# A language tower on one core: who adds the position table, and who subtracts the queries' high halves

## What was changed

The position table stays fp32 and is no longer split. TensorE makes only the one-hot matmuls; VectorE, not ScalarE, takes the bank to `h_all` and adds the position table in the same instruction, placed between the second key feature and the first normalisation's statistics. GpSimd makes the low half of all four pairs of the first exponential in one instruction; VectorE's share of it goes away.

```diff
-                            pe.matmul(dst[:, k * D:(k + 1) * D], onehot[:, c, k * P:(k + 1) * P],
-                                      tab_hl[:, hl, c, :], start=(n == 0), stop=False)
-                        for hl in range(2):
-                            mm = pe.matmul(dst[:, k * D:(k + 1) * D], identh[:, :], pos_hl[:, hl, k, :],
-                                           start=False, stop=(hl == 1))
+                            mm = pe.matmul(dst[:, k * D:(k + 1) * D], onehot[:, c, k * P:(k + 1) * P],
+                                           tab_hl[:, hl, c, :], start=(n == 0), stop=(n == 3))
                     mm.then_inc(sem("embed_mm"), 1)
...
                     after(pe, "qf_lo0", s + 1)
-                    after(pe, "qf_lo0b", s + 1)
...
-                A(pos_hl[:, 0, k], bank2[k][:, 0:D], ACT.Copy).then_inc(sem("pos_hi"), 1)
+                A(pos_tab[:, k], bank2[k][:, 0:D], ACT.Copy).then_inc(sem("pos_out"), 1)
...
-                s = t
-                if live(s, B):
-                    after(act, "embed_mm", s + 1)
-                    A(h_all[:, ds(t * (NT * D), NT * D)], bank_of(u, "embed")[:, :], ACT.Copy, scale=1.0 / TABLE_UP
-                      ).then_inc(sem("h0"), 1)
...
-            for k in range(NT):
-                dve.wait_ge(sem("pos_hi"), k + 1)
-                link(TT(pos_hl[:, 1, k], bank2[k][:, 0:D], pos_hl[:, 0, k], ALU.subtract))
...
                     features(1, kfeat[u], "kexp", "kfeat", s)
                 s = t
                 if live(s, B):
+                    if isinstance(t, int) and t == 0:
+                        dve.wait_ge(sem("pos_out"), NT)
+                    after(dve, "embed_mm", s + 1)
+                    STT(out=h_all[:, ds(t * (NT * D), NT * D)], in0=bank_of(u, "embed")[:, :], scalar=1.0 / TABLE_UP,
+                        in1=pos_tab.rearrange("p k d -> p (k d)"), op0=ALU.mult, op1=ALU.add).then_inc(sem("h0"), 1)
+                s = t
+                if live(s, B):
                     dve.wait_ge(sem("setup_done"), 1)
                     after(dve, "h0", s + 1)
...
-                s = t - 2
-                if live(s, B):
-                    after(dve, "qf_hi", 2 * s + 1)
-                    after(dve, "attn_mm", 2 * s)
-                    TT(qf[1][:, 0:2, :], feat[2][:, 0:2, :], qf[0][:, 0:2, :], ALU.subtract).then_inc(sem("qf_lo0"), 1)
...
-                    pool.tensor_tensor(qf[1][:, 2:4, :], feat[2][:, 2:4, :], qf[0][:, 2:4, :], ALU.subtract
-                                       ).then_inc(sem("qf_lo0b"), 1)
+                    pool.tensor_tensor(qf[1][:, 0:4, :], feat[2], qf[0][:, 0:4, :], ALU.subtract
+                                       ).then_inc(sem("qf_lo0"), 1)
```

More of the change, by code:

```diff
@@ L142, in language_tower @@
         small = sb("small", [P, 64], F32)
-        identh = sb("identh", [P, P], F16)
-        pos_hl = sb("pos_hl", [P, 2, NT, D], F16)
+        pos_tab = sb("pos_tab", [P, NT, D], F32)
         tab_hl = sb("tab_hl", [P, 2, 2, D], F16)
@@ L803, in query_exp @@
                     after(act, f"qf_lo{k}", s)
-                    if k == 0:
-                        after(act, "qf_lo0b", s)
                     A(feat[2 + k].rearrange("p a n -> p (a n)"), bank2[k][:, :], ACT.Exp, bias=cols[:, 5:6]
@@ L901, in hidden_act @@
                     after(act, "qf_lo0", B)
-                    after(act, "qf_lo0b", B)
                     after(act, "qf_lo1", B)
@@ L1044, in _ @@
             link(TT(wv, wv, small[:, SUM:SUM + 2].unsqueeze(2).to_broadcast([P, 2, 5]), ALU.mult))
-            TS(small[:, COEF + 5:COEF + 6], small[:, CW:CW + 1], TABLE_UP, None, ALU.mult)
-            named(TS(small[:, COEF:COEF + 5], small[:, SW:SW + 5], small[:, CW + 3:CW + 4], 0.1 * TABLE_UP, ALU.mult, ALU.mult),
+            TS(small[:, COEF + 5:COEF + 6], small[:, CW:CW + 1], 1.0, None, ALU.mult)
+            named(TS(small[:, COEF:COEF + 5], small[:, SW:SW + 5], small[:, CW + 3:CW + 4], 0.1, ALU.mult, ALU.mult),
                   "parts")
@@ L1087, in _ @@
             dve.wait_ge(sem("ident_in"), 16)
-            link(dve.tensor_copy(identh[:, :], ident[:, :]))
             link(dve.memset(mhalf[:, :], -0.5))
```

## The computation

```python
# embedding: everything that depends on the token, plus sines of the position
out = cw[0] * adaptive + cw[1] * precedence + cw[2] * hierarchy + cw[3] * multiscale + cw[4] * symbol
# adaptive and multiscale depend on the position alone: one table of 256 x 256 for all sequences
h = out
# attention, on the normalised h
q_f = elu(einsum('bhnd,hdf->bhnf', q, proj)) + 1.0
k_f = elu(einsum('bhnd,hdf->bhnf', k, proj)) + 1.0
kv = einsum('bhnf,bhnd->bhfd', k_f, v)
attn = einsum('bhnf,bhfd->bhnd', q_f, kv) / (einsum('bhnf,bhf->bhn', q_f, sum_n(k_f)) + 1e-8)
```

## Baseline

| what | value |
|---|---|
| time, median of 3 runs | 555.9 us (554.78 to 557.31) |
| the profiled execution's own time | 553.39 us |
| its span | 551.6 us |
| granted TensorE clock, mean of the span | 0.964 |
| busy share: TensorE, VectorE, ScalarE, GpSimd | 86%, 85%, 72%, 51% |
| busy in the 40 us from 170 us on: TensorE, VectorE, ScalarE, GpSimd | 39.76, 37.36, 34.31, 34.27 us |
| one step of the full attention pipeline (from one L1573 to the next, 199.61 to 212.34 us) | 12.73 us |

### One profiled run, no edit

One profiled execution on the slowest core, in us unless ns is written; L12 is line 12 of the kernel. 1 busy time (PEld: TensorE's weight loads), 2 busy tenths in 40 slices (PEclk: granted clock), 3 DMA queues, 4 the chain that ended last, 5 costly groups with the idle time before them and its releaser, 6 DMA issues.

```text
span 551.6 us, 15666 instructions
## 1 busy us (share of the span) xinstructions
PE 477.0 (86%) x5975; PEld 383.3 (69%) x5980; DVE 467.9 (85%) x995; ACT 395.1 (72%) x619; POOL 281.1 (51%) x338
## 2 busy tenths in 40 slices
PE   0658999999999999979888999999999648886786
PEld 0546778888888888768777888988898523332443
DVE  4765899999999989876667999998888849999897
ACT  3757888888887888858455678785676458884993
POOL 3013487788888888878362534453543323440000
PEclk9979999999999999979999999999999959999799
DMA  5330001001001100000051000100000000000134
GB/s 197 109 104 21 24 19 30 25 23 23 19 19 19 57 0 1 2 22 21 2 181 46 21 20 20 40 20 20 21 20 2 0 2 0 0 0 2 38 116 152
DMA packets 17459, 20.12 MB, mean 36 GB/s; under 512 B 2389, under 2 KB 14466, under 8 KB 17410
## 3 DMA queue, kind: packets, MB, share of 16 engines
q1 hardware_dynamic: 16690, 19.39, 10.9%
q10 hardware_dynamic: 720, 0.07, 0.1%
HBM read 11.05 MB, written 4.21 MB: 28 GB/s over the span
## 4 chain that ended last, share of the span: by engine, by line
PE 21%; issue 12%; DVE 8%; POOL 5%; ACT 2%; DMA 1%; SPq 1%; DVEq 0%; POOLq 0%; ACTq 0%
PE bank L427 20%; POOL hid_w L1609 2%; POOL hid_w L1613 1%; DMA work<-x_all 1%; DVE x_all L1474 1%; ACT hid_w L999 1%; PE bank L630 1%; DVE x_all L1461 1%; DVE work L1297 1%; SPq L337 1%; DVE stats L1322 1%; DVE work L1315 1%; POOL rstd L1528 1%; ACT x_all L999 0%; DVE stats L1304 0%
## 5 line engine op out<-in xcount | busy, mean ns | idle before, releaser
L1179 DVE SCALAR_TENSOR_TENSOR work<-work,bank 128x1024 f32<-128x1024 f32 x64 | 76.5, 1216 | 18.6 <-ACT work L806 15.8
L427 PE MATMUL bank<-work,hid_w 128*128 128x256 f16 x768 | 86.5, 273 | 2.4 <-DVE work L1365 1.5
L911 ACT ACTIVATE work<-bank,b_c 128x256 f32<-128x256 f32 x128 | 52.4, 468 | 50.0 <-PE bank L427 49.9
L427 PE MATMUL bank<-hid_w,work 128*128 128x256 f16 x768 | 86.3, 273 | 0.0
L427 PEld LDWEIGHTS bank<-work,hid_w 128*128 128x128 f16 x768 | 74.8, 98 | 12.1 <-DVE work L1365 2.5
L427 PEld LDWEIGHTS bank<-hid_w,work 128*128 128x128 f16 x768 | 75.1, 98 | 8.6
L1528 POOL TENSOR_TENSOR rstd<-veps,mhalf 128x2 f32<-128x2 f32 x64 | 54.7, 855 | 38.8 <-DVE veps L1329 18.6
L806 ACT ACTIVATE work<-bank,cols 128x1024 f32<-128x1024 f32 x32 | 33.9, 1110 | 32.8 <-PE bank L553 32.8
L1297 DVE TENSOR_TENSOR work<-work 128x1024 f16<-128x1024 f32 x32 | 47.5, 1485 | 9.5 <-ACT work L916 9.4
L1600 POOL TENSOR_TENSOR work<-work,b_r 128x512 f32<-128x512 f32 x16 | 21.3, 1331 | 61.4 <-DVE work L1376 61.4
L427 PE MATMUL bank<-work,wqkv_hl 128*128 128x256 f16 x384 | 48.0, 276 | 0.5 <-DVE work L1200 0.5
(11 more groups left out here) (220 smaller groups left out, 1145.8 us busy)
## 6 DMA issues: line engine op xcount, KB each, us to landing
work<-x_all SPq DMA_DIRECT2D x16, 256.0 KB, 2.3
out_h<-x_all SPq DMA_DIRECT2D x7, 512.0 KB, 2.9
tokb<-in_x SPq DMA_DIRECT2D x16, 128.0 KB
tokb<-in_x SPq DMA_DIRECT2D x16, 122.0 KB
x_all<-in_w1T SPq DMA_DIRECT2D x1, 1024.0 KB, 11.3
x_all<-in_w2T SPq DMA_DIRECT2D x1, 1024.0 KB, 13.3
h_all<-in_wqkvT SPq DMA_DIRECT2D x1, 768.0 KB, 9.2
work<-in_w_down SPq DMA_DIRECT2D x1, 704.0 KB, 7.1
```

What stands on the lines that cost most here:

```text
L427: mm = pe.matmul(dst, lhs[a], rhs[b], start=first and n == 0, stop=last and n == 2)
L911: A(hid[k][:, g, :], bank2[k][:, g * S:(g + 1) * S], ACT.Gelu, scale=1.0 / WEIGHT_UP, bias=b1_c[:, c:c + 1]).then_inc(sem("gelu"), 1)
L1179: STT(out=f, in0=f, scalar=1.0, in1=bank2[k][:, :], op0=ALU.min, op1=ALU.max).then_inc(sem(name), 1)
```

## Measured

Change in run time: +0.98%.

| | before | after |
|---|---|---|
| time, median of 9 runs each | 554.95 us | 559.33 us |
| ratio | | 1.0098 (95% interval 1.0077 to 1.012): slower by 1.0% |
| the profiled execution's own span | 551.6 us | 557.0 us |
| one full step of the attention pipeline, mean of nine | 12.73 us | 13.11 us |
| busy TensorE, VectorE, ScalarE, GpSimd | 477.0, 467.9, 395.1, 281.1 us | 474.5, 467.6, 389.0, 295.8 us |

The account below looks back on a forecast made before the run. No single engine but a loop of TensorE, ScalarE and VectorE was taken to bound the step; about 12 steps at 0.05 to 0.1 us (-0.9), hand-over +0.2, fill -0.3: about -1 us, 554.9 us, range 550.5 to 558.5.

Parts of the forecast that it names:

- Fewer position matmuls: Full attention step: two pairs of position matmuls fewer on TensorE, about 0.43 us of work, gain 0.05 to 0.1 us.
- the key chain: Full step: key features, exponentials, VectorE's two key feature instructions, then query features; ends at 204.00, TensorE goes on at 204.21.
- TensorE alone sets the pace: Rival for the attention steps: 16 steps gain 0.43 us each, 549.0 us; any gain over 0.5% got chance 0.30.
- GpSimd's idle: Full step, before L1573: 1.17 us of idle cover the 0.98 us by which GpSimd's instruction grows (1.15 to 2.13).
- The 0.80 us that VectorE idled before the query features: Full step: idle behind the normalised attention output barely absorbs VectorE's new 0.68 us; transposes may come 0.1 us later, mostly hidden.
- The hand-over to the next layer: Between layers: GpSimd's idle is shorter there, so its longer instruction adds 0.2 us.
- the fill: Pipeline fill: shorter embeddings at a lower clock give back 0.3 us; first statistics come about half a microsecond later.
- The way to the other side: Rival, 12 full steps: attention output outlasts the idle, loop 0.25 us later each, 3 us, 558.9 us; slower got 0.18.

Follow-up runs that it names:

- the embedding's part alone: Kernel after with the low-half subtraction given back (VectorE pairs 0 and 1, GpSimd 2 and 3): 560.19 us against 553.5, ratio 1.0127.

## Afterwards

### Why the prediction was wrong

The forecast was 554.9 us, no change beyond half a per cent, with 550.5 to 558.5 as its range; measured were 559.33 us against 554.95.

**The main cause.** VectorE's new instruction (0.68 us) stands ahead of the first normalisation's statistics. GpSimd, which needs their aggregate, now waits 0.53 us and starts its gamma multiply 0.58 us later, counted from the start of the query features' matmuls. The multiply therefore begins together with VectorE's one-hot compares and no longer 0.61 us ahead of them. A compare stands still while that multiply runs, so the pair takes 1.65 us and not 1.08; the low half of the attention output behind it, and TensorE's output product behind that, come later, in every step. With the compares replaced by memsets, and all else of the change kept, the step fell from 13.11 to 12.67 us and the time to 552.8 us, against 553.19 for the kernel before in the same session. With the compares cut to 8 of their 256 columns the pair still took 1.39 us, and the step 12.85 us. With the new instruction left out the step was 12.63 us, with the rest of the change left out (the subtraction given back to VectorE) 13.23 us.

**Fewer position matmuls were to give 0.05 to 0.1 us a step, since the key chain ends at the same time as TensorE's own work.** Right: with ScalarE copying the bank and no positions added the step was 12.63 us, 0.11 less than before. In the kernel after, the way from the key features' to the query features' matmuls is 5.00 us against 5.15. That TensorE alone sets the pace, which would have given 0.43 us, is refuted.

**GpSimd's idle was to cover the 0.98 us of its longer subtraction.** Right: with that part alone the kernel took 553.13 us against 553.19, ratio 1.000 (0.9982 to 1.0018).

**The 0.80 us that VectorE idled before the query features were to take up the new instruction, barely.** This is the step that failed. For the query features it holds: they start 2.26 us after their matmuls began, 2.25 before. The transposes of the attention output come 0.19 us later, not 0.1, of which 0.08 us is left at the output product in the run with memsets (5.36 against 5.28 us after the query features' matmuls). But idle time was counted as if VectorE's own list were all that moved. GpSimd's start moved with the statistics, and with it the place where the two engines meet; the sum had no term for that. The sum of a step, in us, by the start of the output product after the query features': +0.08 by the later attention output, +0.43 by the held compares (5.79 against 5.36), and on the rest of the loop -0.15 and -0.02: +0.34, where two neighbouring steps show 13.07 against 12.73 us. The means of nine steps give +0.08, +0.46, -0.15 and -0.02: +0.37, against 13.11 less 12.73.

**The hand-over to the next layer was to cost 0.2 us by GpSimd's longer subtraction, the fill to give 0.3 us back.** The hand-over costs 0.45 us, but GpSimd's part alone makes only 0.11 of it and the embedding's part alone 0.50: it was sized too small and put down to the wrong part. The fill gives nothing back that the traces show; the full steps begin 1.7 us later (see what stays open).

**The way to the other side was a delayed attention output at 0.25 us a step, 558.9 us.** The time came close to the measured 559.33 by luck: the delay of the attention output is worth 0.08 us a step, and the 0.38 us that a step grew come in the main from the held compares, which the prediction does not have. The path is real, but second. With the statistics' aggregation moved ahead of the denominators the pair of compares fell to 1.12 us, yet TensorE waited 0.33 us for the attention output, which now came later, and the step stayed at 13.01 us, 558.93 us in all. By the hold alone about 12.75 us had been expected of that run; it gives the hold's price back only if nothing is moved ahead of the attention output.

**The meeting of the two engines.** Cut to 8 columns, a compare that takes 0.20 to 0.23 us when nothing of GpSimd's runs stood until 0.03 us after the multiply (a pair of 1.39 us), and one of 256 columns until 0.15 us after it (1.65 us): it is when they meet that counts, not the size of the compare. The Trainium skill's page "SBUF — State Buffer", section "Who interferes with whom", has VectorE and GpSimd share one pair of ports that whoever issues first holds for a whole instruction, and counts `tensor_scalar` among VectorE's operations that may claim it; the trace agrees, with the 1.39 and 1.65 us above. The memsets took 0.55 us a pair under the same multiply, as they did with nothing beside them. The same section of the Trainium skill's page leaves a VectorE instruction with at most one SBUF input, outside the two-port modes, alone; the trace agrees with its 0.55 us. That the compare runs in such a mode is an inference from these rows; no record names the mode.

**What stays open.** The kernel after is 1.7 us behind before the full steps begin. Of these, 0.87 us lie ahead of the first of GpSimd's second subtractions (59.43 against 58.56 us), less than the scatter between kernels there, and were not separated from it. The other 0.85 us lie in the two steps from the second to the fourth of them (27.35 against 26.50 us); in one of them the pair of compares takes 2.82 us against 2.19, and with memsets the two steps take 25.67 us, so the held compares are the likely cause there too. That no run removes the new hold alone, with the compares' own work and their old hold left in place, is made up for by arithmetic: where VectorE sets the output product, it starts 0.75 us after the pair of compares, and by that a pair as long as before would hold up nothing.

### What to carry to other kernels

When an instruction is put into an engine's list, follow each result behind it to the other engine that waits for it, and look at what that engine then does at the same time as before and at what it does now. Where VectorE and GpSimd both work from SBUF, compare the durations of the same line in both traces: an instruction with unchanged work and a longer mean is a wait that no list of waits shows. Idle time ahead of the next own instruction covers an insertion only for that engine's own list.

### What the runs showed of the hardware

- A `tensor_scalar` from int32 to fp16, both in SBUF, of 128x256 takes 348 ns in the median. If a GpSimd `tensor_tensor` of 128x512 runs already, it ends 0.15 us after that one, in each loaded step of the six kernels with such compares and whether it began at the same time or up to 0.9 us later: up to 1.46 us for one. At 128x8 it ends 0.03 us after it; the free duration is 0.20 to 0.23 us, the held pair takes 1.39 us.
- Who was first is not settled by the last few hundredths: a compare whose record begins up to 0.03 us ahead of GpSimd's was held all the same (1.45 us, kernel after, 80.27 us), one with a lead of 0.11 us was not.
- The other way round the effect is smaller: GpSimd's beta addition takes 1.38 us where it starts 0.11 us behind the second compare, which has 0.23 us left (214.00 us in the kernel after), and 1.30 us in the run with 8 columns, where the pair is over by then.
- A VectorE subtraction of 128x512 with both operands in SBUF took 0.68 us with no GpSimd instruction beside it and 1.17 us where a GpSimd subtraction of 128x512 had begun 0.53 us ahead of it (kernel before, 83.31 and 210.56 us); in all 15 steps in which they overlapped it ended 0.55 to 0.56 us after GpSimd's.
- VectorE instructions that read one operand from PSUM and one from SBUF kept their duration whatever GpSimd did: the feature instructions' mean was 1216 ns before and 1215 ns after, in 64 each, none under 1203 or over 1222 ns.
- That subtraction taken from VectorE, 1.17 us of its busy time, gained nothing in the kernel before (ratio 1.000), and gained 0.12 us a step (13.23 to 13.11) once VectorE carried the embedding.
